# Graph attention on one core: every second unit's leaky row made by ScalarE and TensorE in PSUM, products two units behind

**Trace summary.** One profiled execution on the slowest core, in us unless ns is written; L12 is line 12 of the kernel. 1 busy time (PEld: TensorE's weight loads), 2 busy tenths in 40 slices (PEclk: granted clock), 3 DMA queues, 4 the chain that ended last, 5 costly groups with the idle time before them and its releaser, 6 DMA issues. The chain is left out here.

```text
span 2606.0 us, 35280 instructions
## 1 busy us (share of the span) xinstructions
PE 2061.5 (79%) x9076; PEld 1142.7 (44%) x9077; DVE 1675.5 (64%) x4178; ACT 1195.4 (46%) x1784; POOL 598.0 (23%) x616
## 2 busy tenths in 40 slices
PE   1676678979999999299999999996926666666666
PEld 1333334545555555177777777774611112121113
DVE  4999842241112212467777777773679999999997
ACT  1389990221222212245555555452536555555555
POOL 0000000000212211367777777771000000000000
PEclk8788788989999999699999999998957888878897
DMA  2600001000000000133333333332000000000000
GB/s 84 198 2 2 2 1 27 1 5 2 1 5 1 5 9 24 40 94 106 103 103 105 99 102 103 100 99 37 1 6 0 1 5 4 8 1 8 8 1 19
DMA packets 129812, 99.11 MB, mean 38 GB/s; under 512 B 77064, under 2 KB 114816, under 8 KB 129426
## 3 DMA queue, kind: packets, MB, share of 16 engines
q0 software_dynamic: 22784, 70.58, 9.4%
q1 hardware_dynamic: 103748, 23.78, 4.7%
q10 hardware_dynamic: 3150, 3.20, 0.4%
HBM read 90.21 MB, written 20.03 MB: 42 GB/s over the span
## 5 line engine op out<-in xcount | busy, mean ns | idle before, releaser
L1728 PE MATMUL at_pn<-at_w,heads 125*65 125x500 f32 (+1 forms) x700 | 392.3, 668 | 212.3 <-DVE at_w L1928 211.0
L875 PE MATMUL cv_py<-counts,part 125*128 125x500 fp8e4 (+1 forms) x2800 | 539.0, 355 | 12.8 <-DVE counts L1077 12.1
L1229 POOL DMA_INDIRECT gm_hs<-table,gm_slot x416 | 455.0, 1094 | 182.2 <-issue 100.2
L1261 PE MATMUL gm_pg<-gm_W,gm_hid 128*128 128x256 f32 x1664 | 389.1, 387 | 0.0
L875 PEld LDWEIGHTS cv_py<-counts,part 125*128 125x128 f16 x2800 | 259.0, 99 | 289.1 <-DVE part L1114 12.5
L1261 PEld LDWEIGHTS gm_pg<-gm_W,gm_hid 128*128 128x128 f32 x1664 | 309.1, 191 | 82.8 <-issue 44.5
L1806 ACT ACTIVATE at_e<-at_leaky,at_el_low 125x500 f32<-125x500 f32 (+1 forms) x350 | 227.8, 665 | 234.2 <-DVE at_leaky L1918 232.0
L1728 PEld LDWEIGHTS at_pn<-at_w,heads 125*65 125x65 f32 x700 | 85.3, 158 | 476.9 <-DVE at_w L1928 457.8
L1918 DVE SCALAR_TENSOR_TENSOR at_leaky<-at_rows,at_el_rest 125x500 f32<-125x500 f32 (+1 forms) x350 | 240.1, 687 | 6.8 <-ACT at_rows L1798 6.1
L689 PE MATMUL cs_acc<-cs_oh_k,cs_oh_s 128*125 128x500 bf16 x547 | 179.3, 466 | 81.4 <-ACT cs_acc L726 39.4
L1294 ACT ACTIVATE gm_high<-gm_gate 128x1024 f16<-128x1024 f32 x104 | 109.9, 1057 | 276.5 <-DVE gm_gate L1329 273.1
(11 more groups left out here) (285 smaller groups left out, 2554.7 us busy)
## 6 DMA issues: line engine op xcount, KB each, us to landing
gm_attr_t<-attr_t SPq DMA_DIRECT2D x416, 32.0 KB
attr_t<-in_edge_attr_t POOLq DMA_DIRECT2D x1, 12500.0 KB
edge_all<-pairs SPq DMA_DIRECT2D x416, 1.0 KB, 1.6
gm_hs<-table,gm_slot POOLq DMA_INDIRECT x416
X<-in_x ACTq DMA_DIRECT2D x5, 625.0 KB
table<-X SPq DMA_DIRECT2D x6, 500.0 KB
out<-at_y POOLq DMA_DIRECT2D x6, 500.0 KB, 8.2
pairs<-row SPq DMA_DIRECT2D x1, 781.2 KB
```

The costliest lines, as they stand in the source:

```text
L875: m = nc.tensor.matmul(py[:, g % 2, h, 0:k * P], part[:, i, h * 128:(h + 1) * 128], C[:, i, s0 * P:(s0 + k) * P], start=first and n == 0, ...
L1229: p.indirect_dma_start(out=hs[:, q, j, :], out_offset=None, in_=dram["table"], in_offset=bass.IndirectOffsetOnAxis(ap=slot[:, q, j:j + 1], ...
L1261: m = nc.tensor.matmul(pg[:, j, :], hid[:, q, j % 2, i, j // 2 * ET:(j // 2 + 1) * ET], W2[:, i, :], start=False, stop=False, skip_group_c ...
L1728: nc.tensor.matmul(pn[:, n % 2, 0:k * P], H[:, i, n % 2, :], w[:, u % EB, 0:k * P], start=first, stop=last).then_inc(used, 1)
```

**Old kernel.**

| what | value |
|---|---|
| time, median of 3 | 2617.59 us (2610.49 to 2617.61) |
| the profiled execution: its own time, its span | 2608.09 us, 2606.0 us |
| VectorE (DVE) busy over the span | 1675.5 us, 64% |
| TensorE (PE) busy over the span | 2061.5 us, 79% |
| ScalarE (ACT) busy over the span | 1195.4 us, 46% |
| GpSimd (POOL) busy over the span | 598.0 us, 23% |
| mean granted TensorE clock | 0.898 of full speed |

**Task.**

```python
h = (feat @ W).reshape(N, H, D)
el = jnp.sum(h * attn_l[None], axis=-1)
er = jnp.sum(h * attn_r[None], axis=-1)
e = jax.nn.leaky_relu(el[src] + er[dst], NEG_SLOPE)     # NEG_SLOPE 0.2
m = jax.ops.segment_max(e, dst, num_segments=N)
ee = jnp.exp(e - m[dst])
s = jax.ops.segment_sum(ee, dst, num_segments=N)
alpha = ee / s[dst]
out = jax.ops.segment_sum(alpha[:, :, None] * h[src], dst, num_segments=N)
out = jax.nn.relu((out + gat_bias.reshape(1, H, D)).reshape(N, H * D))
return jax.nn.relu(out @ lin_W + lin_b)
```

**Change tried.** Units are numbered through all groups and heads. In odd units, ScalarE writes a relu into PSUM: the difference of the two rows (made once for each group and head by GpSimd) plus the per-source column. TensorE then adds the lower row to it, split into three bf16 parts, by a product with a 3 x 125 block of ones. The exponential reads that PSUM tile. Even units keep the leaky row of VectorE. The three parts are made by VectorE at the end of `take_top`, transposed by TensorE into a PSUM tile that shares a bank with others, and copied out by ScalarE. VectorE weighs one unit later, TensorE's products run two units behind, and the weighted tiles have six buffers in place of four. The first rows are transposed one step later (15 for 14), and `leak` looks four units ahead, not three.

```diff
-AHEAD = 3
+AHEAD = 4
+LB = 3
+WB = 6
+LAG = 2
...
+        apart = sb("apart", [P, 2, MOV * P])
+        leaky = sb("leaky", [P, LB, MOV * P])
+        rest = sb("rest", [P, MOV, 2])
+        low_parts = sb("low_parts", [P, 2, MOV, 2, 3], BF16)
+        low_row = sb("low_row", [3, 2, MOV * P], BF16)
+        eye16 = sb("eye16", [P, P], BF16)
+        ones3, zeros3 = sb("ones3", [3, P], BF16), sb("zeros3", [3, BANK], BF16)
         e = sb("e", [P, EB, MOV * P])
-        w = sb("w", [P, EB, MOV * P])
+        w = sb("w", [P, WB, MOV * P])
...
+        pz = pb("pz", [P, 2, BANK])
+        shared = pb("shared", [128, MOV, D])
+        pl = shared[0:P]
+        pot = shared[0:P, 0:2, :].rearrange("p a (b f) -> p (a b) f", f=128)
+        pot2 = shared[:, 2:4, :].rearrange("p a (b f) -> p (a b) f", f=128)
+        p_low = pot[0:3]
...
+        def in_psum(u):
+            return u % 2 == 1
...
+                def apart_of(n):
+                    k = GROUPS[n // 2][1]
+                    p.wait_ge(row_out, n + 1)
+                    need(p, high_done, NB * (n - 1) // 2)
+                    p.tensor_tensor(apart[:, n % 2, 0:k * P], rows[:, n % 2, 0, 0:k * P], rows[:, n % 2, 1, 0:k * P],
+                                    ALU.subtract).then_inc(apart_done, 1)
+                for n in range(2):
+                    apart_of(n)
                 for g, (s0, k) in enumerate(GROUPS):
+                    if g + 1 < NG:
+                        for n in range(2 * g + 2, 2 * g + 4):
+                            apart_of(n)
...
+                    for j in range(k):
+                        m = nc.tensor.matmul(p_low[:, j, 0:P], low_parts[:, g % 2, j, h, :], eye16[:], start=True, stop=True)
                     m.then_inc(rowed, 1)
+
+                def add_low(u):
+                    n = u // NB
+                    k = GROUPS[n // 2][1]
+                    pe.wait_ge(low_out, n + 1)
+                    pe.wait_ge(high_done, u // 2 + 1)
+                    nc.tensor.matmul(pz[:, u // 2 % 2, 0:k * P], ones3[:], low_row[:, n % 2, 0:k * P], start=False, stop=False,
+                                     skip_group_check=True).then_inc(added, 1)
...
+                        if NB * n + i + 2 < UNITS and in_psum(NB * n + i + 2):
+                            add_low(NB * n + i + 2)
+                    late = NB * n + i - LAG
+                    if 0 <= late < UNITS:
+                        n_, i_ = late // NB, late % NB
+                        k_ = GROUPS[n_ // 2][1]
+                        if i_ == 0:
+
+                            need(pe, numd, n_ - 1)
+                        if i_ == NB - 1:
+                            beyond_cap(n_, k_)
+                        product(n_, i_, k_, i_ == 0, i_ == NB - 1)
+                    if g < NG:
+                        if s == 15:
...
-                    need(a, leaked, NB * (n - 1))
+                    need(a, leaked, (NB * (n - 1) + 1) // 2)
+                    need(a, apart_done, n - 1)
+                    need(a, added, NB * (n - 1) // 2)
                     a.copy(rows[:, n % 2, :, 0:k * P].rearrange("p i (k d) -> p i k d", d=P),
                            prow[:, :, 0:k, 0:P]).then_inc(row_out, 1)
+                    a.copy(low_row[:, n % 2, 0:k * P].rearrange("p (k d) -> p k d", d=P), p_low[:, 0:k, 0:P]).then_inc(low_out, 1)
+
+                def high(u):
+                    n, i = u // NB, u % NB
+                    k, h = GROUPS[n // 2][1], n % 2
+                    a.wait_ge(apart_done, n + 1)
+                    if u < 4:
+                        a.wait_ge(pz_begun, 2)
+                    else:
+                        a.wait_ge(exps, u - 3)
+                    a.activation(pz[:, u // 2 % 2, 0:k * P], apart[:, n % 2, 0:k * P], ACT.Relu,
+                                 bias=el_rest[:, i, h:h + 1]).then_inc(high_done, 1)
 
                 def exp(u):
                     n, i = u // NB, u % NB
                     k, h, q = GROUPS[n // 2][1], n % 2, u % EB
-                    a.wait_ge(leaked, u + 1)
                     need(a, weighed, u - EB + 1)
-                    a.activation(e[:, q, 0:k * P], leaky[:, q, 0:k * P], ACT.Exp, bias=el_low[:, i, h:h + 1]).then_inc(exps, 1)
+                    if in_psum(u):
+                        a.wait_ge(added, u // 2 + 1)
+                        ins = a.activation(e[:, q, 0:k * P], pz[:, u // 2 % 2, 0:k * P], ACT.Exp, bias=el_low[:, i, h:h + 1])
+                    else:
+                        a.wait_ge(leaked, u // 2 + 1)
+                        ins = a.activation(e[:, q, 0:k * P], leaky[:, u // 2 % LB, 0:k * P], ACT.Exp, bias=el_low[:, i, h:h + 1])
+                    ins.then_inc(exps, 1)
...
+                        if u + 3 < UNITS and in_psum(u + 3):
+                            high(u + 3)
+                    if n and i == LAG - 1 and n <= 2 * NG:
+                        beyond_cap(n - 1, GROUPS[(n - 1) // 2][1])
...
+                    low, left, parts = r[:, g % 2, 1, 0:k, :], rest[:, 0:k, :], low_parts[:, g % 2, 0:k, :, :]
+                    link(v.scalar_tensor_tensor(low, er, LEAK, m, ALU.mult, ALU.subtract))
+                    link(v.tensor_copy(parts[:, :, :, 0], low))
+                    link(v.tensor_tensor(left, low, parts[:, :, :, 0], ALU.subtract))
+                    link(v.tensor_copy(parts[:, :, :, 1], left))
+                    link(v.tensor_tensor(left, left, parts[:, :, :, 1], ALU.subtract))
+                    v.tensor_copy(parts[:, :, :, 2], left).then_inc(rd, 1)
...
                 def leak(u):
 
                     n, i = u // NB, u % NB
-                    k, h, q = GROUPS[n // 2][1], n % 2, u % EB
-                    if i == 0:
-                        v.wait_ge(row_out, n + 1)
-                    need(v, exps, u - EB + 1)
-                    v.scalar_tensor_tensor(leaky[:, q, 0:k * P], rows[:, n % 2, 0, 0:k * P], el_rest[:, i, h:h + 1],
+                    k, h = GROUPS[n // 2][1], n % 2
+                    v.wait_ge(row_out, n + 1)
+                    need(v, exps, u - 2 * LB + 1)
+                    v.scalar_tensor_tensor(leaky[:, u // 2 % LB, 0:k * P], rows[:, n % 2, 0, 0:k * P], el_rest[:, i, h:h + 1],
                                            rows[:, n % 2, 1, 0:k * P], ALU.add, ALU.max).then_inc(leaked, 1)
...
-                for u in range(AHEAD):
+                for u in range(0, AHEAD, 2):
                     leak(u)
                 for g, s, h, i in group_steps():
                     n = 2 * g + h
                     if g < NG:
                         k = GROUPS[g][1]
-                        if NB * n + i + AHEAD < 2 * NB * NG:
+                        if NB * n + i + AHEAD < UNITS and not in_psum(NB * n + i + AHEAD):
                             leak(NB * n + i + AHEAD)
-                        weigh(n, i)
-                        if i == NB - 1:
-                            beyond_cap(n, k)
+                    late = NB * n + i - 1
+                    if 0 <= late < UNITS:
+                        weigh(late // NB, late % NB)
```

More of the change, by code:

```diff
@@ L1624, in attention @@
         rows = sb("rows", [P, 2, 2, MOV * P])
-        leaky = sb("leaky", [P, EB, MOV * P])
+        apart = sb("apart", [P, 2, MOV * P])
[5 more added lines that the diff above has]
+        ones3, zeros3 = sb("ones3", [3, P], BF16), sb("zeros3", [3, BANK], BF16)
         e = sb("e", [P, EB, MOV * P])
-        w = sb("w", [P, EB, MOV * P])
+        w = sb("w", [P, WB, MOV * P])
         num = sb("num", [65, 2, MOV * P])
@@ L1639, in attention @@
         pn = pb("pn", [65, 2, BANK])
-        pot = pb("pot", [P, MOV, 128])
-        pot2 = pb("pot2", [128, MOV, 128])
-        pl = pb("pl", [P, MOV, D])
+        pz = pb("pz", [P, 2, BANK])
[4 more added lines that the diff above has]
+        p_low = pot[0:3]
         loaded, const, chain = sem("loaded"), sem("const"), sem("chain")
@@ L1645, in attention @@
             "masked", "best", "best_turned", "r", "rowed", "row_out"))
-        leaked, exps, weighed, used = map(sem, ("leaky", "exps", "weighed", "used"))
+        leaked, high_done, added, exps, weighed, used = map(sem, ("leaky", "high", "added", "exps", "weighed", "used"))
+        pz_begun, low_out, apart_done = map(sem, ("pz_begun", "low_out", "apart"))
         numd, nturned, nturn_used, od, oturned, otd, lin, lin_used, stats, root, normed, stored = map(sem, (
@@ L1650, in attention @@
             "beyond_in", "x_leaky", "x_exps", "x_weighed", "x_used"))
-        NCONST = 4
+        NCONST = 7
+        UNITS = 2 * NB * NG
+        def in_psum(u):
+            return u % 2 == 1
         def mask_at(s):
@@ L1687, in _ @@
                 p.memset(eye[:], 0.0).then_inc(const, 1)
-                p.wait_ge(const, 3)
+                p.memset(ones3[:], 1.0).then_inc(const, 1)
+                p.memset(zeros3[:], 0.0).then_inc(const, 1)
+                p.wait_ge(const, 5)
                 p.affine_select(out=eye[:], in_=eye[:], compare_op=ALU.not_equal, fill=1.0, base=0,
```

(42 more changed lines are left out.)

**Effect.** Change in run time: -3.0%.

| | before | after |
|---|---|---|
| time, median of 4 | 2617.02 us (2610.49 to 2617.61) | 2538.15 us (2533.44 to 2540.65) |
| ratio, 95% interval | | 0.9702 (0.9681 to 0.9723) |
| span of the profiled execution | 2606.0 us | 2531.7 us |
| VectorE (DVE) busy | 1675.5 us | 1591.0 us |
| ScalarE (ACT) busy | 1195.4 us | 1278.2 us |

A forecast was written before the change was run, and what follows sets the result against it. The prediction took VectorE to set the attention stage's pace: 97 us gained, less 8 (maxima), 18 (stall), 6 (sixth group) and 2 (constants), makes 63 us faster, so 2555 us, between 2528 and 2582.

The forecast's parts named there:

- 97 us less work on VectorE: Attention stage: 150 leaky instructions 500 wide leave VectorE, each worth 0.65 us from start to start, about 97 us.
- 34 us given back: Costs set against the 97 us: 8 for per-group maxima, 18 of stall, 6 in the sixth group, 2 for constants.
- The main cause: Attention stage: VectorE sets the pace, busy 97.80 us of a 100 us window, so removing its leaky instructions gains about 97 us.
- The stall of 18 us: First leaky row of a new head: 3 us of new VectorE waiting in each of six groups, 18 us lost.
- both fit, TensorE with the least room: Full group: ScalarE's 25 added relus and TensorE's added short bf16 products fit within a period of about 85 us.
- The chain behind the maxima: Seven per-group maxima each get four more short links, about 1.2 us each, 8 us lost in all.
- The sixth group: The search is narrow there, so ScalarE and TensorE come close to VectorE: 6 us less gained.
- The narrow last group: Its 25 narrow leaky instructions also leave VectorE, but ScalarE and TensorE have little room: counted as nothing.
- The 2 us for more constants: Start of the kernel: preparing more constants costs 2 us.
- period of about 85: Expected length in us of a full group's period after the change, with ScalarE busy some 73 us of it.
- about 1.4 us: Assumed time of one TensorE product at this clock, taken as 2 x 720 ns.
- The table loads: Slower case on ScalarE: two function-table loads per relu, 448 us, ending near 2900 us; thought unlikely, slower in all 0.07.

**Why the prediction was right, and which of its terms were not.**

The prediction was 2555 us (2528 to 2582), from 97 us less work on VectorE and 34 us given back. The kernel took 2538.15 us, inside the range, 79 us faster where the sum had 63.

**The main cause held.** VectorE sets the pace of the attention stage before and after, and the gain is the work taken off it. In one full group it is busy 103.10 of 105.44 us before and 89.70 of 91.03 us after. Every second leaky row, 25 instructions per full group at 0.65 us from start to start, is 16.25 us; the period fell by 14.4 us. These four terms make it up: 16.25 for the leaky rows, plus 1.2 for a wait that went away, minus 1.0 for the longer chain behind the maxima, minus 2.1 for GpSimd, is 14.35 us. The gain needs the products two units behind: without them VectorE has the same work and idles.

**The stall of 18 us failed.** The forecast had 3 us of new waiting in each of six groups before the first leaky row of a new head, because fewer VectorE instructions stand ahead of it and because TensorE does four more products before the rows. The first half came true: three VectorE instructions stand between VectorE's last step for the rows and that wait, where six stood before. The second half did not. TensorE, before and then after:

```profile
2366.25 1.05 PE L1728 MATMUL at_pn<-at_w,heads 125*65 125x500 f32 x2 [1.51 <-DVE at_w L1928]
2367.14 1.03 PE L1721 MATMUL at_prow<-at_eye,at_r 125*125 125x125 f32 x8
...
2222.89 1.14 PE L1757 MATMUL at_prow<-at_eye,at_r 125*125 125x125 f32 x8 [1.51 <-DVE at_low_parts L1996]
```

Before, VectorE's last step for the rows ended at 2364.83 us and the transposes began 2.3 us later, behind a product that waited for a weighing. After, it ended at 2222.84 us and they began 0.05 us later. So VectorE's wait for the copied rows stayed at 0.6 us, and its wait ahead of the maximum fell from 1.2 us to nothing. With the later weighing and the later products alone, and all leaky rows on VectorE, both waits went, 2.0 us per group and 10.6 us in all.

**The lag carries more than the forecast said.** The forecast compared busy times per period ("both fit, TensorE with the least room") and did not price the order of TensorE's queue. With the odd units in PSUM but each unit weighed and multiplied at its own step, and four weighted buffers, the kernel took 2600.31 us, a gain of 0.5%: VectorE was busy for 90.50 us of a period of 102.40. With only the products put back to their own step it took 2652.19 us, 1.4% slower than before; with only the weighing put back, 2534.34 us, no loss. In an odd unit TensorE adds the lower row to ScalarE's relu, and ScalarE's exponential waits for it: a new link in the chain from VectorE through TensorE and ScalarE back to VectorE. Behind a product that waits for the weighing, this link closes a loop, and VectorE idles in it: 11.9 us of a period with weighings and products at their own step (102.40 - 90.50), 18.3 us with only the products put back (109.23 - 90.91), and 1.3 us with two units of lag. The Trainium skill says, in "PSUM — Partial Sum Buffer", section "Engine vs sequencer instructions", that matmuls start and complete in program order. The trace agrees: with only the products put back, the row went after two products of 1.89 us together, and started 0.6 us after its relu had ended. The forecast took this part for granted, and came out right because the change had it.

**A term was missing: GpSimd's subtraction, 12 to 13 us.** The wide leaky row on VectorE that meets it takes 1.72 to 1.83 us, not 0.73: VectorE loses 1.0 to 1.1 us, and this happens twelve times; in two heads it is the next weighing that is long (1.72 us), and once a narrow instruction of the search for maxima. With the subtraction on VectorE itself the long instructions vanished (longest leaky row 0.74 us) and the kernel took 2533.98 us, a difference of 4 us that is not clear of the noise; with the subtraction made twice on GpSimd it took 2548.88 us, 10.7 us more. The Trainium skill has this, in "SBUF — State Buffer", section "🔬 SBUF: two separate sides": a VectorE operation with two SBUF inputs and a GpSimd one that reads SBUF exclude each other for a whole instruction, and the one that starts later is blocked. The traces agree that one of them is held: GpSimd's own run was 1.24 to 1.33 us, and VectorE's held instruction ended about half a microsecond after it. Which of the two is held can't be told from the recorded starts when these are this close: VectorE's leaky row was once recorded 0.05 us ahead of the subtraction and was held (1.83 us), once 0.06 us ahead and was not (0.74 us).

**That the sum came so near is in part luck.** The 18 us of stall that did not come and the 12 to 13 us that GpSimd cost and nobody had counted nearly cancel.

**The small terms.** The chain behind the maxima got 1.02 us longer (from the reduction to the leaky row, 2.33 to 3.35 us), where 1.2 was said. The sixth group gained 11.4 us, 3.0 less than a full one, where 6 less was said. The narrow last group was put at nothing; the stretch behind the last maximum got 2.3 us longer. The 2 us for more constants can't be seen: in six kernels with these constants the first maximum came 0.2 us earlier to 3.1 us later than before, and without them, with the later weighing and products alone, 8.9 us later. The "period of about 85" us against which ScalarE and TensorE were held was too short: 105.44 us less what the forecast itself gave back in a full group (16.25 - 1.2 - 3, some 12 us) is 93, and 91.03 was measured. The "about 1.4 us" for a product, as 2 x 720 ns, counts the overlap of its two records twice; 371.0 us for 300 products is 1.24 us. Neither changes the sum.

**The table loads did not come.** The way to a slower kernel was a relu outside the exponential's function table. The attention stage has 14 loads of 1283 ns with the change, as many as without it. The Trainium skill lists relu as a filler of every set, in "ScalarE: Activation LUTs", section "🔬 Table sets: the hidden batching unit"; the trace agrees.

**What to carry to other kernels.**

Work taken off the engine that sets the pace is worth its start-to-start time, here 0.65 us and not the 0.74 us of its duration, but only if the replacement doesn't tie that engine into a loop through another one's queue: look at what stands ahead of the new instruction there, and move what waits behind it. The same relu-and-add was worth 0.5% with every weighing and product at its own step, and 3% with the products two units behind. When an idle engine is given a side job, look whether it starts on the same signal as a VectorE instruction that reads the same memory: here twelve short subtractions on GpSimd cost VectorE 2.1 us per full group, and the kernel with them on VectorE was no slower (a period of 90.5 us for 91.0).

**What the runs showed of the hardware that I had not expected.**

- A VectorE instruction of 125x500 fp32 with two SBUF inputs that runs beside a GpSimd subtraction of the same size took 1.72 to 1.83 us against 0.73. The subtraction itself took 1.24 to 1.33 us where it held up the leaky row, and 1.78 us where a leaky row had begun just before it and the next weighing was held instead:

```profile
2225.40 0.74 DVE L2005 SCALAR_TENSOR_TENSOR at_leaky<-at_rows,at_el_rest 125x500 f32<-125x500 f32 x1 [0.61 <-ACT at_rows L1859]
2225.46 1.78 POOL L1718 TENSOR_TENSOR at_apart<-at_rows 125x500 f32<-125x500 f32 x1 [7.79 <-ACT at_rows L1859]
2226.06 2.31 DVE L2015 SCALAR_TENSOR_TENSOR at_w<-at_e,counts 125x500 f32<-125x500 f32 x2
```

- An exponential that reads PSUM is no slower than one that reads SBUF: 669 against 705 ns at 125x500, and the relu that writes PSUM takes 666 ns.
